# Other chunk sizes in the attention stage of a transformer layer on eight cores

## What was changed

The lists of chunk sizes differ, and nothing else in the program. Cores 1 and 2 of four keep seven chunks, and the chunk of one tile moves from the second place to the first. Core 3 of four has nine chunks in place of eight: one tile, seven times four, and three own tiles at the end; its own tiles now fill the last two chunks (four and three) where before a chunk held one prior and three own tiles and the last held four. `MAXCH` only sizes the input array. Core 0 of four is as it was.

```diff
-SPLITS = [Split(0, 9, [3, 3, 3]), Split(17, 8, [4, 1, 4, 4, 4, 4, 4]), Split(25, 7, [4] * 8)]
+SPLITS = [Split(0, 9, [3, 3, 3]), Split(17, 8, [1] + [4] * 6), Split(25, 7, [1] + [4] * 7 + [3])]
 CORE_SPLIT = [0, 1, 1, 2]
-MAXCH = 8
+MAXCH = 9
```

## The computation

```python
def attn(x):                       # H = 16 heads, dk = 128, CHUNK = 64
    q, k, v = proj(wq), proj(wk), proj(wv)
    q = (q @ fq1_w.T + fq1_b) * (q @ fq2_w.T + fq2_b)
    k = (k @ fk1_w.T + fk1_b) * (k @ fk2_w.T + fk2_b)
    kv = exclusive_cumsum(einsum('bhncd,bhnce->bhnde', kc, vc))
    o = qc @ kv + tril(qc @ kc.T) @ vc
    o = o * rsqrt(mean(o * o) + EPS) * norm_w
    return o @ wo.T

x = layernorm(x + attn(x))
x = layernorm(x + ternary_ffn(x))  # silu(xq @ sign(Wg).T) * (xq @ sign(Wu).T) @ sign(Wd).T
```

## Where the time went without the edit

| what | value |
|---|---|
| time, median of 3 runs (lowest to highest) | 2396.7 us (2383.47 to 2609.16) |
| time of the profiled execution | 2394.09 us |
| span of its slowest core, core 7 (last of four) | 2392.3 us |
| spans of cores 3, 5, 1, 2, 6 | 2386.6, 2385.1, 2372.7, 2368.1, 2357.9 us |
| spans of cores 0 and 4 (nine own tiles) | 2203.8, 2198.9 us |
| TensorE (PE) busy on core 7 | 2280.1 us, 95% |
| VectorE (DVE) and ScalarE (ACT) busy on core 7 | 1077.0 and 822.2 us |
| granted TensorE clock of core 7 | 0.987 |

### One profiled run, no edit

One profiled execution on the slowest core, in us unless ns is written; L12 is line 12 of the kernel. 1 busy time (PEld: TensorE's weight loads), 2 busy tenths in 40 slices (PEclk: granted clock), 3 DMA queues, 4 the chain that ended last, 5 costly groups with the idle time before them and its releaser, 6 DMA issues.

```text
span 2392.3 us, 34691 instructions; the slowest of 8 cores (2198.9 to 2392.3 us)
## 1 busy us (share of the span) xinstructions
PE 2280.1 (95%) x11584; PEld 1100.9 (46%) x11584; DVE 1077.0 (45%) x1709; ACT 822.2 (34%) x993; POOL 213.5 (9%) x404
## 2 busy tenths in 40 slices
PE   3799999999999999999895899999999999999998
PEld 1344544445444444445342444444444444444443
DVE  0111232113311232112577566666666666666656
ACT  0111121112211122112133554555545555455553
POOL 2100101001100001000100101001010010101100
PEclk9899999999999999999998999999999999999999
DMA  7964577446655377545651655464554545555453
GB/s 116 166 76 89 92 121 130 88 85 115 128 94 89 73 138 132 88 89 93 170 88 27 116 96 101 85 106 87 99 99 87 106 83 103 94 92 106 86 100 123
DMA packets 154599, 242.68 MB, mean 101 GB/s; under 512 B 103344, under 2 KB 103344, under 8 KB 152752
## 3 DMA queue, kind: packets, MB, share of 16 engines
q0 software_dynamic: 56912, 208.83, 47.9%
q1 hardware_dynamic: 97504, 31.47, 7.9%
HBM read 410.26 MB, written 7.34 MB: 175 GB/s over the span
## 4 chain that ended last, share of the span: by engine, by line
PE 89%; DVE 4%; issue 3%; DMA 2%; ACT 1%; another core or an unknown queue 1%; POOL 0%; DVEq 0%; POOLq 0%; ACTq 0%; SPq 0%
PE ps L557 28%; PE ps L329 22%; PE ps L368 18%; PE ps L612 14%; DMA wvb<-wv 2%; PE ps L379 1%; PE ps L383 1%; PE ps L396 1%; PE ps L623 1%; PE ps L502 1%; DVE acc L840 1%; DVE am L870 1%; ACT acc L1190 1%; DMA rwb<-wg 1%
## 5 line engine op out<-in xcount | busy, mean ns | idle before, releaser
L329 PE MATMUL ps<-xs,wkb 128*128 128x512 bf16 x2048 | 467.4, 383 | 35.9 <-DMA xs<-xT 31.1
L368 PE MATMUL ps<-wvb,xs 128*128 128x512 bf16 x2048 | 453.8, 379 | 0.8 <-DMA wvb<-wv 0.8
L716 DVE CAST kb<-ps 128x512 bf16<-128x512 f32 (+1 forms) x160 | 108.6, 678 | 632.4 <-PE ps L329 629.9
L612 PE MATMUL ps<-db,pb 128*128 128x512 bf16 x1568 | 393.2, 379 | 0.0
L557 PE MATMUL ps<-xq,rwh 128*128 128x448 f16 x1536 | 314.1, 355 | 33.6 <-DVE T L893 25.6
L329 PEld LDWEIGHTS ps<-xs,wkb 128*128 128x128 bf16 x2048 | 200.1, 99 | 275.6 <-issue 47.1
L1014 DVE TENSOR_TENSOR acc<-ps,acc 128x512 f32<-128x512 f32 x392 | 262.1, 687 | 108.0 <-PE ps L612 108.0
L368 PEld LDWEIGHTS ps<-wvb,xs 128*128 128x128 bf16 x2048 | 199.7, 98 | 239.4 <-issue 1.2
L1100 ACT ACTIVATE t<-ps,bc 128x512 f32<-128x512 f32 (+1 forms) x160 | 108.8, 680 | 522.2 <-PE ps L379 522.1
L1236 ACT COPY cc<-ps 128x448 f32<-128x448 f32 x256 | 135.4, 530 | 373.0 <-PE ps L557 365.5
L1208 ACT ACTIVATE rwh<-rwb 128x2048 f16<-128x2048 bf16 x128 | 244.1, 1909 | 7.9 <-DMA rwb<-wg 6.5
(11 more groups left out here) (94 smaller groups left out, 1671.6 us busy)
## 6 DMA issues: line engine op xcount, KB each, us to landing
xs<-xT POOLq DMA_DIRECT2D x128, 512.0 KB, 9.5
rwb<-wg POOLq DMA_DIRECT2D x64, 512.0 KB, 7.0
rwb<-wu POOLq DMA_DIRECT2D x64, 512.0 KB, 7.1
db<-wd POOLq DMA_DIRECT2D x60, 512.0 KB, 9.8
wkb<-wk POOLq DMA_DIRECT2D x16, 512.0 KB, 11.8
wvb<-wv POOLq DMA_DIRECT2D x16, 512.0 KB, 11.3
wqb<-wq POOLq DMA_DIRECT2D x16, 512.0 KB, 20.6
wob<-wo POOLq DMA_DIRECT2D x16, 512.0 KB, 9.3
```

The lines of the kernel that those rows point to most:

```text
L329: m = e.matmul(PS[bank][:, 0:128 * (sizes[c] - lo)], wv_[:, dt, :], xq_(n, q)[:, i, 128 * lo:], start=(dt == 0), stop=(dt == 15))
L368: m = e.matmul(PS[tt % 2][:, :], xq_(n, q)[:, i, tt * 128:(tt + 1) * 128], wv_[:, i, :], start=(dt == 0), stop=(dt == 15))
L612: m = e.matmul(PS[4 + i % 4][:, :], pb[(4 * k + r) % 8][:, tt * 128:(tt + 1) * 128], dbv[os_][:, r, :], start=(r == 0), stop=(r == 3))
L716: e.tensor_copy(kb[j % 3][:, 0:w], PS[bank][:, 0:w]).then_inc(v_kb, 1)
```

## Expected

TensorE, busy 95% of core 7's span, was taken as the bound; 24 us at borders plus about 2 us short-key overhead, nothing from the start, less a little overlap, made some 25 us longer: 2415 us, range 2393 to 2433.

## Measured

New time over old: 1.052, so slower.

With the new chunk sizes the kernel took 2514.8 us (median of 4 runs, 2509.3 to 2523.3) against 2394.5 us before: 1.052 times the time, 95% interval 1.047 to 1.057. The profiled execution took 2513.94 us. Its slowest core is again core 7, the last of its four. Core 3, the other last one, grew from 2386.6 to 2507.1 us; the cores with eight own tiles also grew, core 5 from 2385.1 to 2445.6 us.

A forecast was written before the change was run, and what follows sets the result against it.

The forecast's parts named there:

- the three borders between groups: Where attention of the last chunk's tiles falls into a chunk of one tile: 8 us lost per border, 24 us in all.
- the chain of an attention tile: At each border, output matmul to normalised output takes 3.7 us; about 3.3 us exposed before the third output, 2 before the second.
- short keys: At each border, key matmuls for the chunk of one tile expose another 2.9 us, as read off core 5 before.
- the keys' own overhead: Overhead of the short keys themselves, beside the waits at the borders: about 2 us.
- The start: First loads and keys' transpose on core 7: gives nothing, five tiles done near 93 us, about as before.
- the wait for the keys' transpose: At the start on cores 1, 2, 5 and 6: may shrink, worth up to 20 us, without setting the end.

## Review

### Why the prediction was wrong

**What was forecast and what came.** The forecast was 2415 us, some 1% slower, with a range of 2393 to 2433 us; it came to 2514.8 us against 2394.5 us, 5.2% slower. The direction was right. The place was half right: the forecast put the loss at the three borders between groups, and half of the new waiting sits ahead of them, in the last chunk of a group. The size was wrong, since a second wait, for a free buffer, was left out at both places.

**The main cause.** VectorE normalises each attention tile into one of two `orm` buffers, from which a transposing DMA carries it to `ox`; the third tile must wait until the first one's transpose has landed. The new chunk sizes press these tiles together at two places. Behind a border, three of them now fall into a chunk of one tile, where it was a chunk of four. In the last chunk of a group, on core 7, four fall into a chunk of three tiles, where it was three in a chunk of four. In the kernel before, the transposes landed after 4.1 us in the median and 18.6 us at most, and VectorE never waited for one. After, their median landing is 10.8 us and the longest 34.0 us, and VectorE waits 101.2 us for them on core 7: 52.7 us behind the borders and 48.5 us in the last chunks. Meanwhile it does not evacuate the next keys, and TensorE waits 76.3 us for those. With four buffers instead of two, and the new chunk sizes kept, these waits are gone on core 7 and the kernel took 2442.9 us: 72 of the 120 us came back.

**Why the transposes land late.** The new order brings the loads together: the chunk of one tile is used up at once, so GpSimd issues two loads of `xs` (four tiles each) and the query weights at 337.1, 349.2 and 351.2 us, where before they were issued at 330.1, 362.3 and 364.4 us. So behind this border the first transposes, issued at 351.5 and 355.0 us, now come after the burst of loads, and land after 25.6 and 22.5 us. Before, they were issued ahead of it, at 354.4 and 357.6 us, and landed after 4.5 and 2.4 us; only the third and fourth, issued behind it, took 17.4 and 18.6 us, and nothing needed their buffers soon. The view of the tile `ox` on core 7, the first two transposes behind the border, before and after:

```profile
DMA to landing us min/median/max: 2.4/3.4/4.5
```

```profile
DMA to landing us min/median/max: 22.5/24.0/25.6
```

Here are the 40 us of core 7 behind that border in the view by stretches (length, then busy time of PE, PEld, DVE, ACT and POOL, granted clock, DMA share, GB/s), first of the kernel after:

```profile
340.00:380.00 40.00, 20.01 (x143) 11.01 (x140) 10.41 (x22) 6.18 (x14) 4.23 (x8) 0.79 0.99 173
```

and then of the kernel before:

```profile
330.00:370.00 40.00, 40.00 (x231) 19.98 (x230) 15.86 (x26) 11.13 (x21) 6.36 (x12) 1.00 0.56 94
```

The DMA engines are busy for 99% after and 56% before. With most of the weight loads of the later groups left out (their attention then isn't the reference's), the median landing of the transposes fell to 3.0 us, the waits for them to 33.7 us and the time to 2443.8 us; with the query weights alone loaded two chunks later, the waits fell to 65.0 us and the time to 2465.7 us. The Trainium skill says in "DMA: Bandwidth & Descriptors", section "Queues, rings and completion order", that each DMA engine takes turns between the queues that have work for it, a packet at a time; the traces agree in so far as bulk loads on GpSimd's queue lengthen transposes on SyncE's from 3.0 to 10.8 us. No run here shows the turns themselves, and 9 us of wait at a border stayed without the weights.

**The term that was right: the chain of an attention tile.** The forecast put 8 us on each border, for output matmuls that wait for the normalised tile before them and for short keys, and 2 us in all for the keys' own overhead. With four buffers the waits of the output matmul are 2.44 and 2.83 us per border, and a group took 283.3 us in place of 273.7 us: 9.6 us, close to the forecast. Of that, at most 4 to 6 us belong to the extra chunk, by the run that put the one-tile chunk second (2428.1 us, 277.5 to 279.2 us a group). The parts are less right than their sum: of the 2.9 us that the forecast read off core 5 for short keys, 1.94 us was an output matmul waiting for the normalised tile, so part of the chain stands in its sum twice. Three borders at 9.6 us would have given some 2423 us, inside the forecast's range; the 2442.9 us with four buffers hold more than that, as told below.

**The step that failed.** The forecast's chain of waits at a border ended at the normalised tile: "the next output must wait for it". The next step, where that tile's buffer comes free, was in the source (two buffers, and a wait for the transpose of two tiles earlier), and the trace of before showed landings of up to 18.6 us behind a burst of loads, but the step was put at nothing, without a reason. It came to 101.2 us of waiting on VectorE. The same step failed for the last chunk of a group, where the forecast put no loss at all: 48.5 us of that wait fall there.

**The tail of the attention stage.** No loss was forecast there. From the third border to the first feed-forward matmul core 7 took 443.7 us in place of 395.7 us. The wait of 15.5 us behind that border is in it. One more wait for a transpose, 27.1 us on VectorE and 24.8 us on TensorE, falls in the last chunk, where GpSimd issues loads of the output weights at 1220.3 and 1233.1 us and the first transpose goes out at 1228.3 us. Those loads are not the whole cause: with the one-tile chunk second they stand around the first transpose in the same way, and on core 7 it landed after 12.5 us, where it took 34.0 us here. What makes up the difference is open. With four buffers core 7 takes 403.8 us; core 3 then still takes 412.6 us in place of 395.9 us, with one wait of 12.9 us for an output weight that VectorE scales late.

**The start.** The forecast that the start gives core 7 nothing held: five tiles were done at some 90 us, where it said 93 us, and by the count of tiles 2.6 us were gained. On core 5 the wait for the keys' transpose fell from 28.9 to 7.9 us, as forecast, but core 5 had the same waits at its borders (53.3 us on VectorE, 61.0 us on TensorE at the output matmul) and ended 60.5 us later.

**What stays open.** With four buffers the kernel is still 2.0% slower than before (2442.9 us). On core 3, the slowest in that profile, this is 8.5 us up to the first border, 10.3 and 9.9 us for two groups and 16.7 us from the third border on. How much of the start belongs to chance is not settled: with the one-tile chunk second, one last core waited 27.6 us for the keys' transpose and the other 2.3 us in the same execution. In each of four such executions one last core took 2423.6 to 2441.8 us and the other 2393.4 to 2399.2 us, so most of what that order loses may lie in this. Open too is why the transposes in the last chunk of a group land late in one group and not in the next: on core 7 the first two took 14.6 and 18.9 us in the first group, 5.5 and 5.0 us in the second, 18.1 and 20.2 us in the third, with the same loads issued around them. With most of the weight loads of the later groups left out they took 2.5 to 5.1 us.

### What to carry to other kernels

When a change packs the same work into a shorter stretch, follow each buffer of that work to where it comes free, not only to where its value is used: a DMA that nobody waited for becomes the bound once its landing time is longer than the time until its buffer is wanted again. Ask of the same stretch what loads it will draw forward: here those loads delayed that very DMA. And on an engine that works in program order, a wait for a buffer holds up whatever comes behind it, here the keys of the next chunk.

### What was not expected of the hardware

- A transposing DMA of 128x512 bf16 between SBUF tiles landed 2.4 us after its issue at best and 34.0 us at worst in the same execution. With four buffers its median was 17.1 us on core 7 and the kernel was faster all the same: late landing cost nothing there, as nobody needed the buffer.
- The wait also costs behind its end. In the stretch from 340 to 380 us after, TensorE was busy for half of the time and its granted clock averaged 0.79, between its levels of 1.2 and 2.4 GHz; 16 key matmuls of 512 columns right behind the wait took 5.56 us at a granted clock of 0.64, and the next 16 took 3.62 us at 1.00. TensorE's busy time rose from 2280.1 to 2312.0 us, for this and for 288 more matmuls.
